# A vision block on one core: the inverse transform as cosine and sine part for half the tokens in plain fp32, and new orders on four engines

## The chip, the cores and the metric

One Trainium2 chip, one of its eight cores. The kernel is a hand-written program of five instruction streams (TensorE, VectorE, ScalarE, GpSimd, SyncE) that meet at semaphores. The metric is the device time of one execution in microseconds, the median over several runs.

## What is computed

The reference, cut to what matters, for 64 images of 196 tokens and 192 channels:

```python
h = tok(x, W, b)                         # 16x16x3 patches, one matmul
h = h + attn(layernorm(h))
h = h + ffn(layernorm(h))
# attn: circular mixing of the tokens, per head
z_star = softmax(x @ W_A, over tokens)   # 12 heads
roll   = z_star[:, :, (j - i) % N] / N
out    = (roll @ (x @ W_V)) @ W_proj + b_proj
# ffn: soft slots, 8 experts of 4 slots
D, C = softmax(logits, over tokens), softmax(logits, over slots)
Y    = C @ (gelu((D.T @ Xn) @ W_down + b_down) @ W_up + b_up)
```

The roll is a circular correlation, so the kernel does it in frequency space: a discrete Fourier transform of the normed tokens by matrix, products with the heads' coefficients, and an inverse transform by matrix.

## The kernel before

Images go in sixteen quads of four. Step s of the main loop does three things at once: the attention of quad s, the feed-forward part of quad s-1, and the norm and forward transform of quad s+1; beside them TensorE embeds up to seven tiles of 128 patch rows (`tile(t)`, lines 676, 689 and `embed`), for quads further on. `tiles_of_steps` hands out the tiles: full steps have seven, step 4 has six, steps 5, 6 and 11 have four, step 12 and later none. In steps 12 to 15 `keep_warm` puts three idle products in their places 0, 5 and 6. A first stage embeds the first tiles and splits the weights; a last stage finishes quad 15.

For one image i of quad s the attention goes: `values` (TensorE; twelve fp32r matmuls, since each operand is split in a rounded high part and a low part, and high x high, high x low, low x high are summed) into bank V; `products` with the coefficients (VectorE, line 745); `spectra_sums` (GpSimd, line 449); the split of u in `u_high` (ScalarE, line 541) and `u_low` (VectorE, line 752); `inverse` (TensorE, twelve fp32r matmuls of 196 columns into bank I, for 2 channel halves x 2 parts x 3 products); the split of the result in `mixed` (ScalarE, line 547) and `mixed_low` (VectorE, line 758), both out of bank I; `project` (TensorE) into bank J; `residual` (VectorE, line 768, with the statistics at line 773). Bank I is one buffer: the next inverse waits until `mixed_low` has read it. All matmuls are recorded at line 980 (helper `mm`), transposes at lines of their own (1042 is `turn_soft` of z_n, the start of a step in this document; 1133 is `turn_dispatch`, 1155 `turn_combine`, 1109 `turn_units`).

The forward transform works on half the tokens: `halves_sums` on GpSimd makes sums and differences of the two token halves, and `forward` needs four plain fp32 matmuls of 98 columns per image.

The order of the work is written out by hand, one list per engine (`step` in each stream). Every engine takes its list strictly in order, so a wait holds up all that stands behind it. SyncE's list (`LOADS`, `MOVES`, `store`) loads pixels, copies the embedded rows `h_rows` into the quads' tiles `h` once a group of rows is done, and stores results.

The weights are split in the first stage by `split_weights` (VectorE, lines 843 and 846): w_v, w_p and the inverse table `inv`.

## Time and profile before

| | us |
|---|---|
| runs of the kernel before: median (lowest, highest) of 3 | 698.33 (696.85, 701.32) |
| the profiled execution | 696.37 |
| its span, first to last instruction | 694.5 |
| TensorE busy in the span | 641.3 |
| VectorE busy | 509.1 |
| ScalarE busy | 368.5 |
| GpSimd busy | 293.0 |

The profiled execution is one of its own; sums of durations are made against it. Busy time of TensorE includes the modelled end of pipelined matmuls, so the distance from one matmul's start to the next says what one costs in a row of them. PE is TensorE, PEld its weight loads, DVE VectorE, ACT ScalarE, POOL GpSimd, SP SyncE.

### The profile page before, as it was taken

To read this page: it belongs to the slowest core of one execution; us is meant where nothing else is said; L and a number is where in the kernel's file an instruction comes from. 1 tells how busy PE (TensorE), PEld (TensorE's weight loads), DVE (VectorE), ACT (ScalarE), POOL (GpSimd) and SP (SyncE) were. 2 spreads that over 40 slices of the span, in tenths; PEclk is the share of its full clock that TensorE was granted. 3 is DMA by queue.
4 is the path that set the end of the run, shared out by engine and by line. 5 is a ranking of instruction groups with operands and counts; after the bars stand their busy time and mean duration, and the time that the engine had idled before them with its cause. 6 is when DMAs were issued, how large, how long until landed. Compare 5 with 4: busy or idle time off the path is not lost.

```text
span 694.5 us, 17053 instructions
## 1 busy us (share of the span) xinstructions
PE 641.3 (92%) x6476; PEld 596.1 (86%) x6476; DVE 509.1 (73%) x1393; ACT 368.5 (53%) x881; POOL 293.0 (42%) x297
## 2 busy tenths in 40 slices
PE   3977799999999999999999999999998898989975
PEld 3966799999999998989999999999997787878864
DVE  2646496879788778888887978878785959585742
ACT  0003144546556575757564656557566757575532
POOL 0005072726434453636361734455362727272310
PEclk9999999999999999999999999999999999999998
DMA  9969745442727264037155361820202011010111
GB/s 239 276 153 193 142 97 123 90 93 70 155 58 160 67 141 95 3 78 153 42 107 118 87 124 38 181 70 2 60 9 51 25 39 34 1 37 2 36 36 36
DMA packets 64060, 61.12 MB, mean 88 GB/s; under 512 B 5547, under 2 KB 63724, under 8 KB 63852
## 3 DMA queue, kind: packets, MB, share of 16 engines
q1 hardware_dynamic: 57874, 54.47, 35.5%
q10 hardware_dynamic: 6106, 5.57, 3.0%
q8 instruction: 52, 0.85, 0.6%
q14 instruction: 28, 0.23, 0.1%
HBM read 40.75 MB, written 9.63 MB: 73 GB/s over the span
## 4 chain that ended last, share of the span: by engine, by line
PE 66%; issue 14%; POOL 7%; DVE 6%; ACT 2%; DMA 2%; SPq 1%; ACTq 1%; POOLq 0%; DVEq 0%
PE bank L980 62%; POOL spec_lo L442 2%; PE bank L1109 2%; POOL sm L454 2%; POOL sm L425 1%; POOL u_spec L449 1%; DVE u_spec_lo L752 1%; DVE c_n L818 1%; DMA x_raw<-in_x 1%; DMA h<-h_rows 1%; DVE sm L723 1%; ACT xln L500 1%; PE bank L1155 1%; SPq L364 1%; DVE x_t L676 1%
## 5 line engine op out<-in xcount | busy, mean ns | idle before, releaser
L980 PE MATMUL bank<-w_tok,x_t 128*128 128x192 f32 x1356 | 246.9, 333 | 22.8 <-DVE x_t L676 17.9
L980 PEld LDWEIGHTS bank<-w_tok,x_t 128*128 128x128 f32 x1356 | 222.2, 193 | 31.7 <-DMA b_tok<-in_tok_b 11.6
L449 POOL TENSOR_TENSOR u_spec<-v_own,v_cross 98x384 f32<-98x384 f32 x64 | 64.2, 1003 | 124.0 <-DVE v_cross L745 124.0
L454 POOL TENSOR_TENSOR sm<-sm,halves 98x16 f32<-98x16 f32 x16 | 46.6, 2911 | 135.1 <-DVE sm L784 135.1
L676 DVE STREAM_TRANSPOSE x_t<-x_raw 128x768 f32<-128x768 f32 x98 | 93.3, 962 | 12.5 <-DMA x_raw<-in_x 12.5
L442 POOL TENSOR_TENSOR spec_lo<-spec,spec_hi 96x392 fp32r<-96x392 f32 x64 | 75.0, 1172 | 18.7 <-ACT spec_hi L511 18.7
L500 ACT ACTIVATE xln<-h,sm 98x192 f32<-98x192 f32 x128 | 59.5, 538 | 40.4 <-DVE sm L723 40.4
L980 PE MATMUL bank<-w_p_hi,mix_t_hi 96*98 96x192 f32 (+1 forms) x256 | 66.8, 261 | 6.1 <-DVE mix_t_lo L758 6.1
L980 PE MATMUL bank<-w_v_hi,spec_hi 96*98 96x192 f32 x256 | 69.2, 270 | 0.0
L980 PE MATMUL bank<-inv_hi,u_spec_hi 98*96 98x196 f32 x256 | 68.4, 267 | 0.1
L689 DVE TENSOR_TENSOR h_rows<-bank,b_tok 128x192 f32<-128x192 f32 x98 | 34.1, 348 | 45.5 <-PE bank L980 45.5
L556 ACT ACTIVATE xn<-h_rows,sm 98x192 f32<-98x192 f32 x128 | 61.1, 541 | 8.5 <-DVE sm L794 8.5
L980 PE MATMUL bank<-w_p_hi,mix_t_lo 96*98 96x192 f32 x256 | 65.0, 254 | 0.0
L980 PE MATMUL bank<-inv_hi,u_spec_lo 98*96 98x196 f32 x256 | 64.8, 253 | 0.0
L980 PE MATMUL bank<-inv_lo,u_spec_hi 98*96 98x196 f32 x256 | 64.8, 253 | 0.0
L980 PE MATMUL bank<-w_v_hi,spec_lo 96*98 96x192 f32 x256 | 64.7, 253 | 0.0
L980 PE MATMUL bank<-w_v_lo,spec_hi 96*98 96x192 f32 x256 | 64.5, 252 | 0.0
L980 PE MATMUL bank<-w_p_lo,mix_t_hi 96*98 96x192 f32 (+1 forms) x256 | 64.4, 252 | 0.0
L768 DVE TENSOR_TENSOR h_rows<-bank,h 98x384 f32<-98x384 f32 x64 | 34.9, 545 | 30.3 <-PE bank L980 30.2
L980 PE MATMUL bank<-pack,sumdif 98*96 98x98 f32 x512 | 55.4, 251 | 0.4 <-POOL sumdif L434 0.2
L433 POOL TENSOR_TENSOR sumdif<-xln 98x192 f32<-98x192 f32 x64 | 40.7, 637 | 28.2 <-ACT xln L500 28.2
L980 PEld LDWEIGHTS bank<-pack,sumdif 98*96 98x96 f32 x512 | 49.4, 163 | 2.7 <-issue 1.4
(122 smaller groups left out, 1438.5 us busy)
## 6 DMA issues: line engine op xcount, KB each, us to landing
x_raw<-in_x SPq DMA_DIRECT2D x192, 168.0 KB, 5.6
out<-h_rows SPq DMA_DIRECT2D x32, 294.0 KB
h<-h_rows SPq DMA_DIRECT2D x114, 73.5 KB
x_raw<-in_x SPq DMA_DIRECT2D x16, 96.0 KB, 7.4
x_raw<-in_x ACTq DMA_DIRECT2D x16, 96.0 KB, 7.7
pack<-in_pack ACTq DMA_DIRECT2D x1, 1198.0 KB
x_raw<-in_x SPq DMA_DIRECT2D x16, 72.0 KB, 6.3
x_raw<-in_x ACTq DMA_DIRECT2D x16, 72.0 KB, 6.6
```

Of the source, the lines that this page charges most:

```text
L364: engine.dma_start(h[quad % 3][at * GRID:(at + count) * GRID, c, i, :], src[r0:r0 + count, :, :]).then_inc(done, 16)
L433: nc.gpsimd.tensor_tensor(sumdif[i][:, 0, :], a[:, 0, :], a[:, 1, :], ALU.add)
L442: nc.gpsimd.tensor_tensor(lo[:, :, :], spec[i][:, :, :], hi[:, :, :].bitcast(F32), ALU.subtract).then_inc(s_spec_lo, 1)
L449: nc.gpsimd.tensor_tensor(u_spec[i % 2][:, :, :], v_own[i % 2][:, :, :], v_cross[i % 2][:, :, :], ALU.add).then_inc(s_u, 1)
L454: nc.gpsimd.tensor_tensor(sm2[:, 5:7, :, :], sm2[:, 2:4, :, :], halves[0:HALF, :, :, :], ALU.pow).then_inc(s_root, 1)
L500: last = nc.scalar.activation(xln[i][:, c, :], h[k % 3][:, c, i, :], ACT.Identity, bias=sm[:, 4, c, i:i + 1], scale=sm[:, 1, c, i:i + 1])
L556: last = nc.scalar.activation(xn[:, i, c, :], h1[:, c, q * QI + i, :], ACT.Identity, bias=sm2[:, 4, c, i:i + 1], scale=sm2[:, 1, c, i:i + 1])
L676: nc.vector.transpose(x_t[n % XT][:, :, :, :].rearrange("p c u t -> p u c t"), x_raw[s][:, :, :, w * PIX:(w + 1) * PIX]).then_inc(s_turn, 1)
L689: nc.vector.tensor_tensor(dst[:, j, :], src[:, 0:DIM], b_tok[:, :], ALU.add).then_inc(s_rows, 1)
L768: nc.vector.tensor_tensor(h1[:, :, q * QI + i, :], J[0:HALF, 0:2 * DIM].rearrange("p (c d) -> p c d", c=2), h[k % 3][:, :, i, :], ALU.add) ...
L980: return nc.tensor.matmul(dst, lhsT, rhs, start=start, stop=stop, **kw)
L1109: last = nc.tensor.transpose(F[i % 2][0:CH, at:at + HALF], xn[:, i, c, s * CH:(s + 1) * CH], ident[0:HALF, 0:HALF])
```

## The change

The token axis of the transform tables is shifted by half a token, so that every cosine row is even and every sine row odd about the middle of the 196 tokens. `inverse` then makes the cosine part and the sine part for the first 98 tokens only: four plain fp32 matmuls of 98 columns on the unsplit u. `u_high`, `u_low` and the split of the inverse table go. ScalarE copies the sine part out of the bank (`mixed_sine`); VectorE adds it to the cosine part for the first half of the tokens and subtracts it, written in reverse, for the second (`mixed_sums`), into a new tile `mix`. `mixed` and `mixed_low` read `mix` in place of the bank. The next inverse waits for `mixed_sums` in place of `mixed_low`; `inverse` itself waits for `spectra_sums`. The four engines' lists are reordered; SyncE's is not. The diff, its unchanged lines cut and the indentation shortened (the four lists in the order GpSimd, ScalarE, VectorE, TensorE):

```diff
 def tables():
...
-j = np.arange(HALF)[:, None]
...
+j = np.arange(HALF)[:, None] + 0.5
...
 def cos_sin(tokens, cos_k, sin_k):
...
-even_s[:, 0] = (-1.0) ** j[:, 0]
+even_s[:, 0] = (-1.0) ** np.arange(HALF)
...
-inv_c, inv_s = cos_sin(t[None], k[:, None], k[:, None])
+inv_c, inv_s = cos_sin(t[None] + 0.5, k[:, None], k[:, None])
...
-inv_parts = sb_parts("inv", [HALF, 2, TOK])
...
-u_parts = [sb_parts(f"u_spec{i}", [HALF, 2, DIM]) for i in range(2)]
+sine = [sb(f"sine{i}", [CH, 2, HALF]) for i in range(2)]
+mix = [sb(f"mix{i}", [CH, 2, TOK]) for i in range(2)]
...
 def spectra_sums(k, i):
...
-    after(pool, s_u_lo, b - 1)
+    after(pool, s_E, b - 1)
...
+    on(spectra_low, s, 2)
+    on(spectra_low, s, 3)
     on(spectra_sums, s, 0)
-    on(spectra_low, s, 2)
+    on(rstd, s + 1)
     on(spectra_sums, s, 1)
-    on(spectra_low, s, 3)
-    on(rstd, s + 1)
     on(spectra_sums, s, 2)
     on(halves_sums, s + 1, 0)
     on(halves_sums, s + 1, 1)
+    on(halves_sums, s + 1, 2)
     on(spectra_sums, s, 3)
-    on(halves_sums, s + 1, 2)
     on(halves_sums, s + 1, 3)
     on(spectra_low, s + 1, 0)
+    on(roots, s)
     on(spectra_low, s + 1, 1)
-    on(roots, s)
...
-def u_high(k, i):
+def mixed_sine(k, i):
...
-    act.wait_ge(s_u, b + 1)
-    after(act, s_E, b - 1)
-    nc.scalar.copy(u_parts[i % 2][0][:, :, :], u_spec[i % 2][:, :, :]).then_inc(s_u_hi, 1)
+    act.wait_ge(s_E, b + 1)
+    after(act, s_ms, b - 1)
+    odd = I[0:CH, 0:2 * TOK].rearrange("p (s c t) -> p s c t", s=2, c=2)[:, :, 1, :]
+    nc.scalar.copy(sine[i % 2][:, :, :], odd).then_inc(s_sine, 1)
...
 def mixed(k, i):
...
-    act.wait_ge(s_E, b + 1)
+    act.wait_ge(s_ms, b + 1)
...
-    nc.scalar.copy(mix_parts[i % 2][0][0:CH, :, :], two_halves(I, CH, TOK)).then_inc(s_mix, 1)
+    nc.scalar.copy(mix_parts[i % 2][0][0:CH, :, :], mix[i % 2][:, :, :]).then_inc(s_mix, 1)
...
     on(unit, s - 1, 1)
     on(unit, s - 1, 2)
     on(unit_evac, s - 1, 0)
+    on(unit_evac, s - 1, 1)
     on(unit, s - 1, 3)
-    on(unit_evac, s - 1, 1)
-    on(u_high, s, 0)
+    on(mixed_sine, s, 0)
     on(unit_evac, s - 1, 2)
     on(unit_evac, s - 1, 3)
+    on(mixed, s, 0)
+    on(normed, s + 1, 0)
     on(logits_copy, s - 1)
-    on(u_high, s, 1)
-    on(mixed, s, 0)
+    on(normed, s + 1, 1)
+    on(mixed_sine, s, 1)
     on(dispatch_exp, s - 1)
+    on(combine_exp, s - 1)
+    on(normed, s + 1, 2)
+    on(mixed, s, 1)
     on(dispatch_evac, s - 1)
-    on(normed, s + 1, 0)
-    on(normed, s + 1, 1)
-    on(u_high, s, 2)
-    on(combine_exp, s - 1)
-    on(mixed, s, 1)
-    on(normed, s + 1, 2)
     on(normed, s + 1, 3)
-    on(u_high, s, 3)
+    on(mixed_sine, s, 2)
+    on(spectra, s + 1, 0)
+    on(spectra, s + 1, 1)
+    on(mixed, s, 2)
     on(combine_evac, s - 1)
-    on(spectra, s + 1, 0)
+    on(spectra, s + 1, 2)
+    on(mixed_sine, s, 3)
     on(slots_evac, s - 1)
-    on(mixed, s, 2)
-    on(spectra, s + 1, 1)
+    on(spectra, s + 1, 3)
+    on(mixed, s, 3)
     on(gelu, s - 1)
-    on(mixed, s, 3)
-    on(spectra, s + 1, 2)
-    on(spectra, s + 1, 3)
-    on(y_evac, s - 1)
     on(heads_evac, s + 1)
     on(heads_turned, s + 1)
+    on(y_evac, s - 1)
     on(heads_exp, s + 1)
...
-def u_low(k, i):
-    dve.wait_ge(s_u_hi, k * QI + i + 1)
-    hi, lo = u_parts[i % 2]
-    nc.vector.tensor_tensor(lo[:, :, :], u_spec[i % 2][:, :, :], hi[:, :, :].bitcast(F32),
-                            ALU.subtract).then_inc(s_u_lo, 1)
+def mixed_sums(k, i):
...
+    b = k * QI + i
+    dve.wait_ge(s_sine, b + 1)
+    after(dve, s_mix_lo, b - 1)
+    even = I[0:CH, 0:2 * TOK].rearrange("p (s c t) -> p s c t", s=2, c=2)[:, :, 0, :]
+    odd = sine[i % 2][:, :, :]
+    nc.vector.tensor_tensor(mix[i % 2][:, :, 0:HALF], even, odd, ALU.add)
+    nc.vector.tensor_tensor(mix[i % 2][:, :, HALF:TOK][:, :, ::-1], even, odd, ALU.subtract).then_inc(s_ms, 1)
...
 def mixed_low(k, i):
...
-    nc.vector.tensor_tensor(lo[0:CH, :, :], I[0:CH, 0:2 * TOK].rearrange("p (c k) -> p c k", c=2),
-                            hi[0:CH, :, :].bitcast(F32), ALU.subtract).then_inc(s_mix_lo, 1)
+    nc.vector.tensor_tensor(lo[0:CH, :, :], mix[i % 2][:, :, :], hi[0:CH, :, :].bitcast(F32),
+                            ALU.subtract).then_inc(s_mix_lo, 1)
...
 def split_weights():
-    whole = ((w_v, w_v_parts), (w_p, w_p_parts), (inv, inv_parts))
+    whole = ((w_v, w_v_parts), (w_p, w_p_parts))
...
-    dve.wait_ge(s_parts, 3)
+    dve.wait_ge(s_parts, 2)
...
+    on(output, s - 2, 2)
     on(unit_scale, s - 1)
     tile(turn, 0)
-    tile(turn, 1)
-    on(output, s - 2, 2)
-    on(products, s, 0)
     on(output, s - 2, 3)
-    tile(turn, 2)
-    tile(rows, 0)
-    on(products, s, 1)
     on(norm_stats, s + 1, 0)
     on(norm_stats, s + 1, 1)
-    on(u_low, s, 0)
+    on(products, s, 0)
     on(norm_stats, s + 1, 2)
+    tile(turn, 1)
+    tile(rows, 0)
     on(norm_stats, s + 1, 3)
+    on(norm_moments, s + 1)
+    on(products, s, 1)
+    tile(turn, 2)
     tile(rows, 1)
-    on(norm_moments, s + 1)
+    on(mixed_sums, s, 0)
+    on(norm_shift, s + 1)
+    on(mixed_low, s, 0)
+    tile(turn, 3)
+    tile(rows, 2)
+    on(products, s, 2)
     on(slot_max, s - 1)
-    on(products, s, 2)
-    on(mixed_low, s, 0)
+    on(combine_sub, s - 1)
+    on(mixed_sums, s, 1)
     on(slot_recip, s - 1)
-    on(norm_shift, s + 1)
-    on(u_low, s, 1)
-    tile(rows, 2)
-    on(combine_sub, s - 1)
-    tile(turn, 3)
+    tile(turn, 4)
+    on(residual, s, 0)
     on(products, s, 3)
-    on(u_low, s, 2)
+    on(mixed_low, s, 1)
+    tile(turn, 5)
     on(combine_norm, s - 1)
     on(slot_inputs, s - 1)
-    on(mixed_low, s, 1)
-    on(residual, s, 0)
+    on(mixed_sums, s, 2)
+    on(residual, s, 1)
+    on(mixed_low, s, 2)
+    tile(turn, 6)
     tile(rows, 3)
-    tile(turn, 4)
-    on(u_low, s, 3)
-    on(mixed_low, s, 2)
-    on(residual, s, 1)
-    tile(turn, 5)
+    on(mixed_sums, s, 3)
     on(residual, s, 2)
     on(mixed_low, s, 3)
     on(hidden_blocks, s - 1)
     tile(rows, 4)
-    tile(turn, 6)
     on(residual, s, 3)
     on(unit_moments, s)
     tile(rows, 5)
+    on(head_max, s + 1)
+    on(head_norm, s + 1)
     on(output, s - 1, 0)
-    on(head_max, s + 1)
     on(output, s - 1, 1)
-    on(head_norm, s + 1)
     tile(rows, 6)
...
 def values(k, i):
...
-        pe.wait_ge(s_parts, 6)
+        pe.wait_ge(s_parts, 4)
...
 def inverse(k, i):
...
-    pe.wait_ge(s_u_lo, b + 1)
-    after(pe, s_mix_lo, b)
+    pe.wait_ge(s_u, b + 1)
+    after(pe, s_ms, b)
...
+    dst = I[0:CH, 0:2 * TOK].rearrange("p (s c t) -> p s c t", s=2, c=2)
...
-            last = mm_parts(I[0:CH, s * TOK:(s + 1) * TOK],
-                            [part[:, c, s * CH:(s + 1) * CH] for part in u_parts[i % 2]],
-                            [part[:, c, :] for part in inv_parts], start=(c == 0), stop=(c == 1))
+            last = mm(dst[:, s, c, :], u_spec[i % 2][:, c, s * CH:(s + 1) * CH], inv[:, c, 0:HALF])
...
 def combine(k):
...
-        pe.wait_ge(s_mix_lo, QI * (k + 2))
+        pe.wait_ge(s_ms, QI * (k + 2))
...
     on(head_coefs, s)
     tile(0)
     on(turn_units, s - 1, 0)
+    on(turn_units, s - 1, 1)
     on(values, s, 1)
-    on(turn_units, s - 1, 1)
+    on(inverse, s, 0)
     on(turn_units, s - 1, 2)
     tile(1)
     on(turn_units, s - 1, 3)
     on(values, s, 2)
+    tile(2)
     on(logits, s - 1)
-    on(inverse, s, 0)
+    on(inverse, s, 1)
     on(turn_logits, s - 1)
-    tile(2)
+    on(project, s, 0)
+    tile(3)
+    on(values, s, 3)
     on(turn_dispatch, s - 1)
-    on(values, s, 3)
-    on(project, s, 0)
-    on(inverse, s, 1)
+    on(inverse, s, 2)
+    on(forward, s + 1, 0)
+    on(forward, s + 1, 1)
     on(slot_inputs, s - 1)
-    tile(3)
-    on(forward, s + 1, 0)
+    on(project, s, 1)
     on(turn_combine, s - 1)
-    on(forward, s + 1, 1)
     on(turn_slots, s - 1)
-    on(inverse, s, 2)
-    on(project, s, 1)
-    on(expert_down, s - 1)
     on(forward, s + 1, 2)
     on(inverse, s, 3)
+    on(forward, s + 1, 3)
     on(project, s, 2)
-    on(forward, s + 1, 3)
+    on(expert_down, s - 1)
     tile(4)
+    on(heads, s + 1)
     on(project, s, 3)
+    on(turn_heads, s + 1)
+    tile(5)
     on(expert_up, s - 1)
-    on(heads, s + 1)
-    tile(5)
-    on(turn_heads, s + 1)
+    on(head_tokens, s + 1)
     on(combine, s - 1)
-    on(head_tokens, s + 1)
     tile(6)
```

## Rows read from the trace of the kernel before

**Rows 1.** The page, part 1: busy us, share of the span, instructions.

```profile
PE 641.3 (92%) x6476; PEld 596.1 (86%) x6476; DVE 509.1 (73%) x1393; ACT 368.5 (53%) x881; POOL 293.0 (42%) x297
```

**Rows 2.** Busy time by stretch (start:end in us), columns in the first line.

```profile
core 0: us, PE busy (x) PEld busy (x) DVE busy (x) ACT busy (x) POOL busy (x), PEclk, DMA share, GB/s
66.00:70.00 4.00, 4.00 (x28) 3.03 (x28) 1.08 (x2) 0.00 (x0) 0.00 (x0) 0.64 0.98 191
...
269.49:304.23 34.74, 33.58 (x370) 31.06 (x369) 29.29 (x82) 22.84 (x55) 17.80 (x18) 1.00 0.16 37
417.11:456.18 39.07, 39.07 (x405) 36.88 (x404) 32.07 (x88) 23.05 (x55) 18.18 (x18) 1.00 0.49 106
495.25:531.98 36.73, 33.62 (x371) 30.96 (x368) 28.90 (x84) 23.05 (x55) 17.85 (x18) 1.00 0.13 31
567.46:602.92 35.46, 32.09 (x357) 29.22 (x356) 24.77 (x75) 22.86 (x55) 18.11 (x18) 1.00 0.10 25
638.39:670.00 31.61, 27.80 (x303) 24.98 (x301) 20.59 (x58) 13.87 (x34) 9.46 (x7) 1.00 0.07 21
```

**Rows 3.** Timeline of TensorE in a full step: start us, duration us, then what.

```profile
435.52 2.22 PE L980 MATMUL bank<-w_tok,x_t 128*128 128x192 f32 x12
437.57 0.85 PE L980 MATMUL bank<-pack,sumdif 98*96 98x98 f32 x8
...
442.70 0.31 PE L980 MATMUL bank<-inv_hi,u_spec_hi 98*96 98x196 f32 x1
...
443.84 0.26 PE L980 MATMUL bank<-w_p_hi,mix_t_hi 96*98 96x192 f32 x1
...
444.93 0.85 PE L980 MATMUL bank<-pack,sumdif 98*96 98x98 f32 x8
445.61 2.14 PE L980 MATMUL bank<-w_tok,x_t 128*128 128x192 f32 x12
```

**Rows 4.** Waits in step 13 (567.46 to 602.92): us in total, times, longest.

```profile
PE bank L1155 <- DVE c_n L818: 1.2, 1, 1.2
PE bank L980 <- DVE mix_t_lo L758: 1.1, 1, 1.1
...
PE bank L1133 <- ACT d_e L570: 0.8, 1, 0.8
```

**Rows 5.** Groups by line and shape: busy us, mean ns of one | idle before.

```profile
L689 DVE TENSOR_TENSOR h_rows<-bank,b_tok 128x192 f32<-128x192 f32 x98 | 34.1, 348 | 45.5 <-PE bank L980 45.5
L697 DVE BATCH_NORM_STATS2 st<-h 98x6 f32<-98x192 f32 x128 | 36.1, 344 | 0.2 <-DMA h<-h_rows 0.2
L500 ACT ACTIVATE xln<-h,sm 98x192 f32<-98x192 f32 x128 | 59.5, 538 | 40.4 <-DVE sm L723 40.4
L541 ACT CAST u_spec_hi<-u_spec 98x384 fp32r<-98x384 f32 x64 | 32.5, 508 | 4.5 <-POOL u_spec L449 4.5
L515 ACT COPY zh<-bank 128x196 f32<-128x196 f32 x16 | 5.2, 322 | 16.4 <-PE bank L980 16.4
```

**Rows 6.** Timeline of VectorE in the first stage, split_weights and the transpose behind it.

```profile
60.91 0.75 DVE L843 CAST inv_hi<-pack 98x392 fp32r<-98x392 f32 x1
61.70 0.82 DVE L846 TENSOR_TENSOR w_v_lo<-xn,w_v_hi 96x384 fp32r<-96x384 f32 x1
...
63.31 1.38 DVE L846 TENSOR_TENSOR inv_lo<-pack,inv_hi 98x392 fp32r<-98x392 f32 x1
64.62 0.96 DVE L676 STREAM_TRANSPOSE x_t<-x_raw 128x768 f32<-128x768 f32 x1
```

**Rows 7.** Timeline of TensorE in the same stretch; idle time before in brackets.

```profile
65.88 3.00 PE L980 MATMUL bank<-w_tok,x_t 128*128 128x192 f32 x12 [1.80 <-DVE h_rows L689]
```

**Rows 8.** Three VectorE tiles by name: duration ns min/median/max, first and last start.

```profile
L752 DVE TENSOR_TENSOR u_spec_lo<-u_spec,u_spec_hi x64: 514/545/1259, 88.8 to 656.6; 98x384 fp32r<-98x384 f32 x64
...
L758 DVE TENSOR_TENSOR mix_t_lo<-bank,mix_t_hi x64: 543/550/564, 92.3 to 662.0; 96x392 fp32r<-96x392 f32 x64
...
L818 DVE TENSOR_TENSOR c_n<-c_s,c_m x16: 425/1095/1098, 133.2 to 681.0; 98x256 f32<-98x256 f32 x16
```

**Rows 9.** Waits over the whole span: us in total, times, longest.

```profile
DVE mix_t_lo L758 <- ACT mix_t_hi L547: 10.9, 14, 1.7
```

More of the change, by code:

```diff
@@ L297, in build @@
         s_u = sem("s_u")
-        s_u_hi = sem("s_u_hi")
-        s_u_lo = sem("s_u_lo")
         s_E = sem("s_E")
+        s_sine = sem("s_sine")
+        s_ms = sem("s_ms")
         s_mix = sem("s_mix")
```

## The prediction

> **What bounds the kernel now.** I read the page's busy shares first [rows 1]: TensorE 92%, VectorE 73%, ScalarE 53%, GpSimd 42%. A share over the whole span hides stages, so the next view is busy time by stretch, one stretch per step of the main loop [rows 2]. A step runs from one transpose of z_n (turn_soft) to the next. There are three kinds. In the full steps, which embed seven tiles (1 to 3 and 7 to 10; 417.11 to 456.18 stands for them), TensorE is busy for all of 39.07 us while VectorE is busy for 32.07. Step 4 has one tile less and I count it with them: eight. There TensorE sets the period, and only fewer or shorter matmuls help. In the steps with fewer tiles (5 and 6, 11, 12 to 14) TensorE waits: 34.74 us with 33.58 busy, 36.73 with 33.62, 35.46 with 32.09. The waits of such a step are serial hand-overs, not load [rows 4]: TensorE waited 1.2 us for c_n, 1.1 for mix_t_lo, 0.8 for d_e. All three are one matmul group standing right behind the group that feeds its producer, with no tile in between. So order matters in these steps and matmul length in the others.
>
> **The change part by part.** *Inverse.* Twelve fp32r matmuls of 196 columns become four plain fp32 ones of 98 columns, each on record as two instructions. Their form (98x96 stationary, 98 moving columns, fp32, eight instructions per image) is that of the forward transform, so its duration is measured. From the first matmul of an inverse to the first of the next group is 443.84 - 442.70 = 1.14 us; a forward takes 445.61 - 444.93 = 0.68 [rows 3]. The saving is 0.46 per image, 1.84 per step. If nothing else waits, a full step takes 39.07 - 1.84 = 37.23.
>
> *VectorE.* Per image u_low goes (median 0.545), mixed_low changes from one PSUM and one SBUF input (0.550) to two SBUF inputs, which is u_low's kind (0.545) [rows 8], and two sums of 96x196 come, one input in PSUM; the nearest row is the 128x192 add out of PSUM, 0.348 [rows 5]. Balance: 2 x 0.348 + 0.545 - 0.545 - 0.550 = +0.15 per image, +0.6 per step: 32.7 busy in 37.2. No row shows a write in reverse; between 0.348 and the 1.1 of the slowest 256-column two-input operation [rows 8] I take 0.348, since the shape is nearest.
>
> *ScalarE.* u_high (0.508) goes, a 196-column copy out of PSUM comes (0.322) [rows 5]: -0.19 per image. At 23.05 of 39.07 busy it bounds nothing by load. GpSimd keeps its operations.
>
> *New hand-overs.* An image now goes inverse, ScalarE copy, VectorE sums, ScalarE rounding, VectorE low part, project: 0.32 + 0.62 + 0.48 + 0.55, about 2.1 us with the hops, where it was 1.1; in front of the inverse the rounding and low part of u (1.1 us) go. What covers it is the order. I laid the new TensorE order end to end (groups as in [rows 3], a tile 437.57 - 435.52 = 2.05) and set VectorE and ScalarE in theirs against it, from the step's start. Between the end of an inverse and its project stand 7.4, 7.6, 5.7 and 5.0 us of other matmuls, so projects seldom wait. VectorE is tied with TensorE in two places: products 0, which now stands behind one transpose, two outputs and two norm_stats, ends near 4.9 where values 1 wants its bank at 4.9; and from products 3 (values 3 ends near 18.6) to mixed_low 2 (near 25.1, project 2 due at 25.1) VectorE never rests, so turn_slots, inverse 3 and project 2 each stand within 0.15 of waiting. I allow 0.3 for the two: a full step saves 1.5. Eight of them: 12.0. Step 0 has no feed-forward work beside it and saves 1.5 by the same count.
>
> *Light steps.* Four tiles less make the floor of steps 12 to 14 39.07 - 1.84 - 4 x 2.05 = 29.0. The new order puts inverse 1, turn_logits, project 0 and values 3 where turn_dispatch waited for d_e, both forwards, slot_inputs and project 1 in front of turn_combine, and expert_down and heads between project 2 and project 3. My count leaves one wait of 0.65 (project 3 behind residual 2 and mixed_low 3) and ends at 30.0; with 0.9 for what it misses, 30.9: 4.6 saved in each, 13.8. Steps 5 and 6 (three tiles less) come to 32.6 with 0.7 of waiting at values 2: 2.1 each, 4.2. Step 11 has neither tiles nor fillers at its end, and the chain from heads to z_n stays: 3.2. Step 15 and the last stage (638.39 to 670 in [rows 2]) hold 31.61 - 27.80 = 3.8 of TensorE waits; by the same count residual 3 comes 3.0 earlier, and in the tail combine_sub and combine_exp, moved ahead, give 0.5: 3.5. The chain through roots and units behind residual 3 is not touched.
>
> *Start.* split_weights loses the rounding and the low part of inv, 0.79 and 1.31 us from start to start [rows 6]; the transpose behind them is what TensorE stood 1.80 us for [rows 7]. All 1.8 goes: what is late next are the spectra of image 3 and the landing of the next pixels, both later than the tile that moves up. Behind that idle time the granted clock was 0.64 for 4 us (66 to 70 us in [rows 2]), a loss of 1.4 us between the levels 1.2 and 2.4 GHz, which should go with the idle time. Bounds 1.8 and 3.2; I take 2.8.
>
> *DMA.* No transfer changes its size. SyncE's copies of h wait for rows 3 of a step, which VectorE now does later in its order, and norm_stats reads them a step on, now earlier in the order. So far it waited 0.2 us for them in all [rows 5], so I take nothing; if that cover goes, each us of lateness stalls VectorE once in each of the six steps behind a finished row group.
>
> Sum: 2.8 + 1.5 + 12.0 + 4.2 + 3.2 + 13.8 + 3.5 = 41.0. The profiled execution took 696.37 (span 694.5), so 655.4. It lay 2.0 below the median of the three runs, 698.33; I add 0.6 of that and say 656.
>
> **The rivals.** *One: only the matmuls shorten.* The waits of the light steps last as long as before because they are chains between engines, and the new hand-overs take back what the order gives. Then 1.84 in each of nine TensorE-bound steps and 1.8 at the start: 18.4, about 678. For it: a shorter matmul does not shorten a wait. Against: each of the three waits of [rows 4] gets other matmuls in front.
>
> *Two: mixed_low is held up by GpSimd.* The trace has the mechanism: u_low with two SBUF inputs went from 0.545 to 1.259 at worst, c_n from 0.425 to a median of 1.095, while mixed_low with one PSUM input stayed at 0.543 to 0.564 [rows 8]. If mixed_low 1 and 2, in the stretch where VectorE never rests, are each held for 0.71, the step loses 1.4 less the 0.3 allowed: 1.1 in 15 steps, 16 us, 672. For it: mixed_low 1 stands right behind products 3, which also releases spectra_sums on GpSimd. Against: VectorE is then there first, and half of u_low's calls ran undisturbed beside the same GpSimd load.
>
> The Trainium skill ("SBUF — State Buffer", Who interferes with whom) says that a VectorE instruction with two SBUF inputs and a GpSimd instruction that reads SBUF take a shared port in turn, the later one blocking fully. The trace agrees as to who is slowed: mixed_low with its PSUM input never was. By that rule the change's new mixed_low is exposed and its old one was not, which speaks against it; u_low, equally exposed, leaves.
>
> *Three, slower: VectorE waits for ScalarE at every hand-over.* VectorE now waits for ScalarE eight times a step (four sines, four roundings), and each stands in one queue with pairs of 192-column activations, 2 x 0.538 [rows 5]. If every one meets such a pair, 32.7 + 8 x 1.08 = 41.3, which is 2.3 over the present full step; it decides from 0.8 us per wait on. Eight full steps +18, steps 5, 6 and 11 +9 together (29.29, 29.29 and 28.90 busy [rows 2], and the same 0.6 and 8.6), the others unchanged, the start and the tail -6: about 717. Against: today's hand-over of this kind cost 10.9 us in all for 64 of them, 1.7 at most [rows 9].
>
> That the change does not do what it says is hardly open: the new inverse has the form of a measured row.
>
> **How the numbers follow.** Forecast 0.66, own range 643 to 668 (the low end is the floor with few waits: a full step at 37.23, steps 12 to 14 near 29.5; the high end nearly doubles every wait that I allow). Rival one 0.13, rival two 0.12, rival three 0.05, and 0.04 that VectorE's ties eat nearly all and the time stays. The range 643 to 678 takes in rivals one and two and leaves out some 0.18. About 1% is what a measurement of this kernel can tell from no change; faster by more than that: 0.91, within: 0.04, slower: 0.05.
>
> **What would show it.** Right: inverses of eight instructions 0.68 long; full steps of 37.2 to 37.8 with TensorE busy throughout; steps 12 to 14 of 30 to 31.5; no idle before the tile at 64 us and a clock near 1.00 behind it; VectorE near 33 in a full step. Wrong: TensorE waits for v_cross, mix or mix_t_lo of over 1 us in full steps; mixed_low at a mean over 0.8 (rival two); VectorE waiting over 0.5 us per call for sine or mix_t_hi (rival three); light steps still at 34 to 35 (rival one).

## The result and the profile after

The kernel after takes 669.54 us, median of 4 runs (666.47 to 670.54), beside 699.07 us for the kernel before in the same session (696.85 to 701.32): ratio 0.956, 95% interval 0.953 to 0.960. The profiled execution took 668.57 with a span of 666.7, so 27.8 of span were saved where the forecast's terms add up to 41.0.

The page of after, part 1, answers to [rows 1]:

```profile
PE 618.1 (93%) x6220; PEld 574.2 (86%) x6220; DVE 508.8 (76%) x1455; ACT 356.3 (53%) x881; POOL 281.4 (42%) x297
```

The shares look like before. The stages don't. Busy time by stretch of after, the columns and the order of the stretches as in [rows 2] (start of the run, step 5, a full step, step 11, step 13, and step 15 with the last stage, here to the end of the span):

```profile
66.00:70.00 4.00, 3.40 (x31) 2.76 (x32) 1.32 (x3) 1.22 (x4) 2.76 (x3) 1.00 0.94 192
...
263.30:297.09 33.79, 31.94 (x353) 29.33 (x352) 29.14 (x87) 22.08 (x55) 17.34 (x19) 1.00 0.17 37
409.42:447.73 38.31, 37.60 (x390) 35.23 (x388) 31.98 (x93) 22.39 (x55) 17.36 (x19) 1.00 0.50 106
486.05:520.38 34.33, 31.62 (x355) 29.31 (x352) 28.09 (x87) 22.18 (x55) 14.93 (x18) 1.00 0.14 31
552.43:582.77 30.34, 29.73 (x341) 27.52 (x340) 25.28 (x79) 21.64 (x55) 17.42 (x19) 1.00 0.13 32
613.12:666.70 53.58, 41.75 (x432) 35.16 (x429) 27.36 (x80) 24.02 (x58) 9.29 (x8) 0.93 0.13 35
```

Step 13 fell from 35.46 to 30.34, as forecast. The full step fell from 39.07 to 38.31 only, and TensorE, which never rested in it before, now rests 38.31 - 37.60 = 0.71. So the matmuls got shorter and a new wait took part of it. The operations themselves cost what the forecast said. TensorE's timeline of after, a forward transform, an inverse and the next project (start, duration):

```profile
434.17 0.84 PE L986 MATMUL bank<-pack,u_spec 98*96 98x98 f32 x8
434.85 0.84 PE L986 MATMUL bank<-pack,sumdif 98*96 98x98 f32 x8
```

From start to start the inverse takes 0.68 (1.14 in [rows 3]). Groups by line of after (busy us, mean ns | idle before):

```profile
L764 DVE TENSOR_TENSOR mix_t_lo<-mix,mix_t_hi 96x392 fp32r<-96x392 f32 x64 | 35.6, 557 | 5.7 <-ACT mix_t_hi L549 5.7
...
L759 DVE TENSOR_TENSOR mix<-bank,sine 96x196 f32<-96x196 f32 x64 | 22.1, 345 | 0.0
L758 DVE TENSOR_TENSOR mix<-bank,sine 96x196 f32<-96x196 f32 x64 | 22.0, 344 | 1.8 <-ACT sine L543 1.8
```

The sums take 0.344 and 0.345 (0.348 assumed), and the write in reverse, the second of the two, costs nothing. mixed_low takes 0.557 (0.545 assumed), and VectorE waits 5.7 us in all for ScalarE's rounding, 1.8 for the sine part. What TensorE waits for is another thing, the first line of its waits before and after (us in total, times, longest):

```profile
PE bank L980 <- DVE x_t L676: 17.9, 4, 11.6
```

```profile
PE bank L986 <- DVE x_t L678: 28.7, 15, 11.7
```

x_t is the transposed pixels of a tile, and the wait that recurs in the steps is that for tile 0, the first tile of a step. What stands in front of its transpose on VectorE is unit_scale, three small operations of 98x8 (it turns the roots, GpSimd's operation of 2.9 us at a step's end, into the scale of the units). Before and after, one tile of VectorE by name (duration ns min/median/max):

```profile
L789 DVE SCALAR_TENSOR_TENSOR sm<-sm x16: 155/156/167, 115.1 to 669.4; 98x8 f32<-98x8 f32 x16
...
L794 DVE SCALAR_TENSOR_TENSOR sm<-sm x16: 166/166/167, 115.5 to 669.8; 98x8 f32<-98x8 f32 x16
```

```profile
L795 DVE SCALAR_TENSOR_TENSOR sm<-sm x16: 156/404/993, 112.1 to 642.8; 98x8 f32<-98x8 f32 x16
L798 DVE RECIPROCAL sm<-sm x16: 202/203/204, 113.1 to 643.0; 98x8 f32<-98x8 f32 x16
L800 DVE SCALAR_TENSOR_TENSOR sm<-sm x16: 166/699/702, 113.3 to 643.3; 98x8 f32<-98x8 f32 x16
```

The first and the last have medians of 404 and 699 ns and take up to 993 and 702; before, the same two had medians of 156 and 166 ns and never took more than 167. The timelines of step 9 of after show why, first GpSimd, then VectorE, then TensorE:

```profile
405.63 2.92 POOL L455 TENSOR_TENSOR sm<-sm,halves 98x16 f32<-98x16 f32 x1 [10.35 <-DVE sm L790]
408.51 3.02 POOL L443 TENSOR_TENSOR spec_lo<-spec,spec_hi 96x392 fp32r<-96x392 f32 x3
```

```profile
410.36 0.22 DVE L795 SCALAR_TENSOR_TENSOR sm<-sm 98x8 f32<-98x8 f32 x1
410.61 0.20 DVE L798 RECIPROCAL sm<-sm 98x8 f32<-98x8 f32 x1
410.85 0.70 DVE L800 SCALAR_TENSOR_TENSOR sm<-sm 98x8 f32<-98x8 f32 x1
411.47 0.96 DVE L678 STREAM_TRANSPOSE x_t<-x_raw 128x768 f32<-128x768 f32 x1
```

```profile
412.58 2.19 PE L986 MATMUL bank<-w_tok,x_t 128*128 128x192 f32 x12 [0.71 <-DVE x_t L678]
```

Before, GpSimd and VectorE at the same place:

```profile
412.33 2.91 POOL L454 TENSOR_TENSOR sm<-sm,halves 98x16 f32<-98x16 f32 x1 [8.42 <-DVE sm L784]
421.38 1.00 POOL L449 TENSOR_TENSOR u_spec<-v_own,v_cross 98x384 f32<-98x384 f32 x1 [6.14 <-DVE v_cross L745]
```

```profile
417.58 0.16 DVE L789 SCALAR_TENSOR_TENSOR sm<-sm 98x8 f32<-98x8 f32 x1
...
418.01 0.17 DVE L794 SCALAR_TENSOR_TENSOR sm<-sm 98x8 f32<-98x8 f32 x1
```

In the list before, GpSimd ended a step with roots, and spectra_sums came next, which waits for the next step's products: beside unit_scale GpSimd stood still. In the new list three spectra_low follow the roots (image 1 of the same step and images 2 and 3 from the head of the next), and they run from 408.51 to 411.53, just while VectorE does unit_scale. L800 ends when that row ends. From here on an operation of VectorE that takes longer than it does alone, and ends with an operation of GpSimd, is called held.

### The profile page after: what moved, and what is told of

It reads as the page before. It is cut to its first block, busy times and chain, and to the rows that moved or that the text cites. A ratio compares the mean times of both kernels' runs of the same rounds, so it can differ in the third digit from the quotient of the medians.

```text
span 666.7 us, 16665 instructions
## 1 busy us (share of the span) xinstructions
PE 618.1 (93%) x6220; PEld 574.2 (86%) x6220; DVE 508.8 (76%) x1455; ACT 356.3 (53%) x881; POOL 281.4 (42%) x297
## 4 chain that ended last, share of the span: by engine, by line
PE 71%; DVE 14%; issue 5%; ACT 4%; DMA 3%; POOL 2%; SPq 1%; ACTq 1%; DVEq 0%; POOLq 0%
PE bank L986 65%; PE bank L1114 3%; DMA x_raw<-in_x 3%; DVE h_rows L843 3%; DVE x_t L678 3%; ACT L524 1%; DVE h_rows L691 1%; SPq L380 1%; DVE h_rows L774 1%; ACT z_e L524 1%; DVE st L779 1%; DVE sm L795 1%; DVE st L699 1%; PE bank L1131 1%; DVE z_n L736 1%
## 5 line engine op out<-in xcount | busy, mean ns | idle before, releaser
L986 PE MATMUL bank<-w_tok,x_t 128*128 128x192 f32 x1356 | 252.0, 338 | 31.7 <-DVE x_t L678 28.7
L986 PEld LDWEIGHTS bank<-w_tok,x_t 128*128 128x128 f32 x1356 | 226.2, 196 | 39.2 <-issue 19.0
L450 POOL TENSOR_TENSOR u_spec<-v_own,v_cross 98x384 f32<-98x384 f32 x64 | 68.0, 1062 | 125.7 <-DVE v_cross L747 125.7
L501 ACT ACTIVATE xln<-h,sm 98x192 f32<-98x192 f32 x128 | 62.5, 539 | 38.9 <-DVE sm L725 38.8
L443 POOL TENSOR_TENSOR spec_lo<-spec,spec_hi 96x392 fp32r<-96x392 f32 x64 | 65.8, 1048 | 0.0
L986 PE MATMUL bank<-pack,u_spec 98*96 98x98 f32 x512 | 55.1, 250 | 0.2 <-DVE mix L759 0.2
L986 PEld LDWEIGHTS bank<-w_p_hi,mix_t_hi 96*98 96x98 f32 (+1 forms) x256 | 42.1, 164 | 14.4 <-DVE mix_t_lo L764 7.3
L986 PEld LDWEIGHTS bank<-pack,u_spec 98*96 98x96 f32 x512 | 49.0, 163 | 5.1 <-issue 5.1
L986 PE MATMUL bank<-pack,sumdif 98*96 98x98 f32 x512 | 51.6, 248 | 0.4 <-POOL sumdif L435 0.2
L549 ACT CAST mix_t_hi<-mix 96x392 fp32r<-96x392 f32 x64 | 33.0, 516 | 29.9 <-DVE mix L759 29.3
```

What stands on the lines that cost most here:

```text
L443: nc.gpsimd.tensor_tensor(lo[:, :, :], spec[i][:, :, :], hi[:, :, :].bitcast(F32), ALU.subtract).then_inc(s_spec_lo, 1)
L450: nc.gpsimd.tensor_tensor(u_spec[i % 2][:, :, :], v_own[i % 2][:, :, :], v_cross[i % 2][:, :, :], ALU.add).then_inc(s_u, 1)
L501: last = nc.scalar.activation(xln[i][:, c, :], h[k % 3][:, c, i, :], ACT.Identity, bias=sm[:, 4, c, i:i + 1], scale=sm[:, 1, c, i:i + 1])
L549: nc.scalar.copy(mix_parts[i % 2][0][0:CH, :, :], mix[i % 2][:, :, :]).then_inc(s_mix, 1)
L986: return nc.tensor.matmul(dst, lhsT, rhs, start=start, stop=stop, **kw)
```

## The experiments

Theory A: VectorE's unit_scale is held by those three GpSimd operations, and tile 0 is late behind it. Theory B: VectorE is simply too full. Theory C: VectorE's 1.15 us wait for the exponential at a step's end makes it late.

**Place on VectorE.** In VectorE's list, output 2 of quad s-2 goes behind tile 0's transpose (e1); or outputs 0 and 1 go back between the head operations (e4).

```diff
-on(output, s - 2, 2)
 on(unit_scale, s - 1)
 tile(turn, 0)
+on(output, s - 2, 2)
```

> The changed kernel with one move in VectorE's list: output 2 of quad s-2 behind the transpose of tile 0 in place of ahead of unit_scale. Theory A (TensorE stands 0.71 us in a full step for the transpose of tile 0, because that stands behind rows 6, output 2 and a slowed unit_scale): the transpose comes 0.46 us earlier, the wait falls from 0.71 to about 0.25, a full step from 38.31 to about 37.85, and the eleven steps with a tile 0 give about 5 us: near 664.5. Theory B (VectorE is simply full: 32.0 busy of 38.3, and a wait taken away in one place comes back in another): full steps stay at 38.3, 669 to 670. Theory C (the 1.15 us that VectorE idles for heads_exp push the whole end of its list): no change either, 669 to 670.

669.46 us, ratio 0.957 (0.955 to 0.960): no gain where A said 664.5. The first operation of unit_scale came earlier and was held longer (its median rose from 404 to 682 ns): the operation moved away had only filled time in which unit_scale was kept out. So the miss agrees with the hold of theory A, but alone it doesn't rule out theory B.

```diff
-on(head_max, s + 1)
-on(head_norm, s + 1)
 on(output, s - 1, 0)
+on(head_max, s + 1)
 on(output, s - 1, 1)
+on(head_norm, s + 1)
```

> The changed kernel with outputs 0 and 1 of quad s-1 back between head_max and head_norm as in the kernel before, so that VectorE has work while ScalarE does heads_exp. Theory A: rows 6 waits for tile 6 all the same, so nothing behind it moves: 669 to 670, full steps 38.3. Theory C: VectorE's 1.15 us of idle time shrink by 0.5 or more and the transpose of tile 0 comes that much earlier: full steps near 37.8, about 664. Theory B: no change.

668.5 us, 0.954 (0.953 to 0.956): no gain that can be told from noise, full steps 38.3. Ahead of step 9 the 1.15 us are gone, but 1.64 us of waiting for TensorE stand ahead of output 0 instead; and z_n (L736), in ten of its sixteen calls now beside a low part, has a median of 0.58 where it had 0.32. So e4 doesn't decide on theory C: what came earlier was held elsewhere. e2 decides: there the 1.15 us stand as in after, and the full step is 37.67.

**GpSimd's order.** All four low parts go ahead of the roots (e2); e3 is e1 and e2 together.

```diff
-on(spectra_low, s, 2)
-on(spectra_low, s, 3)
 on(spectra_sums, s, 0)
...
 on(spectra_low, s + 1, 0)
-on(roots, s)
 on(spectra_low, s + 1, 1)
+on(spectra_low, s + 1, 2)
+on(spectra_low, s + 1, 3)
+on(roots, s)
```

> The changed kernel with one move in GpSimd's list: all four spectra_low of quad s+1 ahead of roots, so that none runs beside unit_scale. Theory A: the two slow instructions of unit_scale (medians 0.404 and 0.699, at worst 0.99) go back to about 0.16, the transpose of tile 0 comes 0.55 us earlier in the usual full step and 1.3 earlier in steps 1, 5, 6 and 7: about 8 us in all, near 661.5; unless the low parts of images 2 and 3, which now run beside mixed_low 2 and 3, slow those. Theory B: full steps stay at 38.3, 669 to 670. Theory C: no change, 669 to 670.

> Both moves at once. Theory A: no idle time of TensorE ahead of tile 0, full steps of 37.3 to 37.5, 9 to 10 us less than the changed kernel: near 660. Theory B: 669 to 670, the idle time moved to another matmul of the full step. Theory C: 669 to 670.

e2: 656.26 us, 0.938 (0.936 to 0.941). e3: 655.71, 0.937 (0.933 to 0.940), which can't be told from e2. Thirteen us less than after, by moving three entries of GpSimd's list, with the same work; theory A had said 8 for it. Steps 5 and 9 of e2:

```profile
259.92:292.35 32.43, 31.94 (x353) 29.33 (x352) 27.87 (x87) 22.08 (x55) 17.70 (x19) 1.00 0.17 39
400.27:437.94 37.67, 37.56 (x390) 35.18 (x388) 31.36 (x93) 22.44 (x55) 17.44 (x18) 1.00 0.52 108
```

```profile
L795 DVE SCALAR_TENSOR_TENSOR sm<-sm x16: 156/158/169, 111.8 to 632.0; 98x8 f32<-98x8 f32 x16
...
L800 DVE SCALAR_TENSOR_TENSOR sm<-sm x16: 166/168/168, 112.3 to 632.4; 98x8 f32<-98x8 f32 x16
```

The full step has 0.11 of rest where after had 0.71, and L795 and L800 are back at medians of 158 and 168 ns. Theory B falls: the same VectorE work fits. The moved low parts do slow mixed_low, as the expectation feared (mean 0.602, at worst 1.235, where after had 0.557 and 0.848), but TensorE waits for it 4.5 us in all, in e2 as in after.

**Overlap or place?** After's list, with one wait added (e8); or only image 1's low part ahead of the roots (e6).

```diff
 on(roots, s)
+if 0 <= s < QUADS - 1:
+    pool.wait_ge(s_unit, s + 1)
 on(spectra_low, s + 1, 1)
```

> The kernel after with one wait added on GpSimd: after the roots it waits until VectorE has finished unit_scale of the same step before it begins the three low parts that stand behind it. Their place in the list is unchanged. Theory A (VectorE's eight small operations are held because GpSimd works beside them, not because of where the low parts stand): unit_scale's operations fall back to 0.17 us each, TensorE's idle time ahead of its first tile of the step goes from 0.71 to under 0.2, full steps 37.4 to 37.9, and the whole 655 to 660; the low parts come 1 to 1.5 us later, which costs nothing as long as the second values have the first image's products and tile 0 ahead of them. Rival (the place: the low parts behind the roots are late for the values): 667 us or more, with TensorE waiting for a low part.

657.07 us, 0.938 (0.935 to 0.942). GpSimd's row now waits for VectorE and comes later, and the kernel is 12 us faster. GpSimd and VectorE of e8 in step 9:

```profile
401.23 2.99 POOL L443 TENSOR_TENSOR spec_lo<-spec,spec_hi 96x392 fp32r<-96x392 f32 x3 [2.49 <-DVE sm L802]
```

```profile
400.56 0.16 DVE L797 SCALAR_TENSOR_TENSOR sm<-sm 98x8 f32<-98x8 f32 x1
...
400.99 0.17 DVE L802 SCALAR_TENSOR_TENSOR sm<-sm 98x8 f32<-98x8 f32 x1
```

So it is the overlap, not the place.

```diff
 on(spectra_low, s + 1, 0)
+on(spectra_low, s + 1, 1)
 on(roots, s)
-on(spectra_low, s + 1, 1)
```

> The kernel after with one entry of GpSimd's list moved: the low part of image 1 goes back ahead of the roots, so that two low parts and not three follow behind the roots. Theory A (VectorE's unit_scale is held for as long as the row of low parts lasts that begins with the roots' end): one low part of 1 us less in that row, so the row ends 1 us earlier while the roots come 1 us later; the roots' end and so unit_scale's own start are 1 us later too, the row then ends at the same moment as now, and the time stays within 3 us of the 669 of the kernel after. If instead it is the count of low parts beside unit_scale that prices it: a third to a half of the 13 us that moving all of them gave, so 663 to 665. Rival (the roots are late, and any work moved ahead of them costs): above 672.

663.85 us, 0.949 (0.946 to 0.952): six of the thirteen, as the count of low parts would have it, but not for that reason. My reason for "within 3 us" was wrong too. The roots did not come later, since GpSimd idles ahead of them anyway (10.35 us in after's row above, until VectorE's L790), and the low part fits there. The row ended 1 us earlier instead: full steps 37.77, while steps 1, 5 and 7 (38.75, 33.78, 39.14), where VectorE comes earlier, kept their loss.

**How long the hold lasts.** Each low part is cut into two operations of half the size (e10).

```diff
-nc.gpsimd.tensor_tensor(lo[:, :, :], ...)
+nc.gpsimd.tensor_tensor(lo[:, 0, :], ...)
+nc.gpsimd.tensor_tensor(lo[:, 1, :], ...)
```

> The kernel after with each low part of the forward spectra on GpSimd cut into two operations of half the size, in the same place. Theory A (VectorE's operation waits for the end of the one GpSimd operation that runs, about 1.0 us here, and goes ahead at the boundary): unit_scale's second operation, 0.70 us now, ends at the next boundary of 0.5 us, so its median falls below 0.5 and the maximum of the first below 0.6; TensorE's idle time ahead of its first tile of a full step falls from 0.71 to 0.2 to 0.5; 658 to 666 in all, if the halves cost GpSimd no more than 0.2 us per pair. Rival (VectorE is held until GpSimd's whole row of low parts ends): medians unchanged or longer, 668 to 673.

662.35 us, 0.945 (0.942 to 0.948). GpSimd and VectorE of e10 in step 9:

```profile
404.45 0.60 POOL L444 TENSOR_TENSOR spec_lo<-spec,spec_hi 96x196 fp32r<-96x196 f32 x1
405.02 0.59 POOL L443 TENSOR_TENSOR spec_lo<-spec,spec_hi 96x196 fp32r<-96x196 f32 x1
405.58 0.59 POOL L444 TENSOR_TENSOR spec_lo<-spec,spec_hi 96x196 fp32r<-96x196 f32 x1
```

```profile
404.58 0.50 DVE L796 SCALAR_TENSOR_TENSOR sm<-sm 98x8 f32<-98x8 f32 x1
405.12 0.20 DVE L799 RECIPROCAL sm<-sm 98x8 f32<-98x8 f32 x1
405.35 0.29 DVE L801 SCALAR_TENSOR_TENSOR sm<-sm 98x8 f32<-98x8 f32 x1
```

Each held operation ends within 0.03 of the end of the GpSimd operation that it runs beside (405.08 against 405.05, 405.64 against 405.61), with the next one already queued. So VectorE waits for one operation, not for the row, and each of the two can wait once. TensorE's rest in the full step fell by 0.13 only (0.71 to 0.58, outside the 0.2 to 0.5 expected), which is what the two lost together: 0.22 + 0.70 against 0.50 + 0.29. The larger gain lies in steps 1 and 5 to 7 (1.85 to 1.00 of rest in step 5), where both used to be held (0.98 and 0.70 in step 5).

**Which operations are held.** unit_scale's two SCALAR_TENSOR_TENSOR become products with a constant, one operand each (e9), or reciprocals (e11). The second of the two:

```diff
-nc.vector.scalar_tensor_tensor(sm2[:, 4, :, :], sm2[:, 0, :, :], -1.0, sm2[:, 1, :, :], ...)
+nc.vector.tensor_scalar(sm2[:, 4, :, :], sm2[:, 0, :, :], -1.0, None, ALU.mult)   # e9
+nc.vector.reciprocal(sm2[:, 4, :, :], sm2[:, 1, :, :])                            # e11
```

> The kernel after, every list unchanged, with unit_scale's two operations that read two tiles of SBUF replaced by operations of the same size that read one (a product with a constant), and the reciprocal between them left; it leaves out the added and the multiplied second operand of unit_scale, so the units' scale is not the reference's. Theory A (what holds VectorE is having two operands in SBUF while GpSimd works: the reciprocal, with one operand, takes 203 ns beside GpSimd and alone): both operations fall to 0.15 to 0.25 us with GpSimd's three low parts beside them, full steps 37.4 to 37.9, and 655 to 660 in all. Rival (any small operation of VectorE is late there, because of the waits on the roots and of the two semaphores between): the two stay at 0.4 to 0.7 us, 667 to 671.

668.47 us, 0.954 (0.952 to 0.956): missed. With one operand the two are held just as long. e9:

```profile
L795 DVE TENSOR_SCALAR sm<-sm x16: 161/406/997, 113.0 to 645.5; 98x8 f32<-98x8 f32 x16
L797 DVE RECIPROCAL sm<-sm x16: 202/203/203, 114.1 to 645.7; 98x8 f32<-98x8 f32 x16
L799 DVE TENSOR_SCALAR sm<-sm x16: 172/700/703, 114.3 to 646.0; 98x8 f32<-98x8 f32 x16
```

> The kernel after, every list unchanged, with unit_scale's two SCALAR_TENSOR_TENSOR operations replaced by two more reciprocals of the same 98x8 shape, one behind the other through the same two waits; it leaves out the second operands, so the units' scale is not the reference's. The run before it showed that a product with a constant, which reads one tile, is held as long as the two it replaced, and that the reciprocal between them is not (203 ns beside GpSimd and alone). Theory A (the form of the operation decides: some forms on SBUF go through what GpSimd occupies, the reciprocal does not): all three at 0.20 to 0.25 us with GpSimd's three low parts beside them, TensorE idle ahead of its first tile of a full step under 0.2, full steps 37.4 to 37.9, and 655 to 660 in all. Rival (the place in VectorE's list, or the semaphores between the three, make them late, whatever they are): 0.4 to 0.7 us in the first and the last, 666 to 671.

655.47 us, 0.936 (0.933 to 0.938). Same places, same waits, and three low parts still beside them (GpSimd's row in step 9 runs from 399.65 to 402.67, these from 401.50 to 402.16). e11:

```profile
L795 DVE RECIPROCAL sm<-sm x16: 191/193/204, 112.0 to 631.7; 98x8 f32<-98x8 f32 x16
L797 DVE RECIPROCAL sm<-sm x16: 202/203/204, 112.2 to 631.9; 98x8 f32<-98x8 f32 x16
L799 DVE RECIPROCAL sm<-sm x16: 202/203/204, 112.5 to 632.1; 98x8 f32<-98x8 f32 x16
```

So the form of the operation decides beside these low parts: SCALAR_TENSOR_TENSOR from two SBUF tiles and TENSOR_SCALAR from one are held, RECIPROCAL is not. The Trainium skill ("SBUF — State Buffer", Who interferes with whom) has both kinds: two SBUF inputs contend with GpSimd's reads, and tensor_scalar can also take the shared pair, in a mode with two ports. The trace agrees with the first by 0.70 against 0.17 us; that e9's operations ran in such a mode no row here shows. What GpSimd runs decides as well: z_n, a TENSOR_SCALAR of 128x196, begins in after while the roots still run (408.35 against their end at 408.55 in step 9) and takes the 0.32 it takes alone, but 0.58 to 0.60 beside a low part (e4).

**The order alone.** The new arithmetic in the lists of the kernel before (e5); mixed_sine and mixed_sums take the old places of mixed and mixed_low, which come one entry later (mixed_low of image 0 two). For one image, against the list before:

```diff
 # ScalarE, image 1
-on(mixed, s, 1)
+on(mixed_sine, s, 1)
 on(normed, s + 1, 2)
+on(mixed, s, 1)
```

> The new arithmetic (cosine and sine part in plain fp32, the mixed features' low part on VectorE) with every engine's list in the order of the kernel before: the copy of the sine part takes the old place of the copy of the high part and that copy comes one entry later; the sums take the old place of the low part and it comes one entry later. Theory A (the arithmetic gives about 1.8 us in each of the fifteen and more steps that TensorE bounds, the order gives the rest, mostly in the four light steps, and GpSimd's row of low parts takes some of it back): 676 to 684 us, full steps 37.2 to 38.0, steps 13 and 14 within 0.8 of the 35.5 they had before. Rival (the order costs more than it gives, so that the arithmetic alone is faster than the change): below 667 us, full steps under 37.3. Second rival (the two additional hand-overs per image between ScalarE and VectorE need the new order): above 690 us, with TensorE waiting over 1 us per call for the mixed features' low part.

680.23 us, 0.974 (0.970 to 0.979). A full step and step 13 of e5, and TensorE's first wait in step 13:

```profile
403.26:440.79 37.53, 37.53 (x390) 35.35 (x388) 32.26 (x92) 22.34 (x55) 17.20 (x18) 1.00 0.50 110
549.41:583.61 34.20, 30.96 (x342) 27.68 (x341) 24.11 (x79) 22.23 (x55) 17.18 (x18) 1.00 0.10 26
```

```profile
PE bank L986 <- DVE mix_t_lo L764: 2.3, 4, 1.1
```

The arithmetic alone saves 19 of the 30 us, and in the full steps it is 0.78 better than the change, with no rest at all. The light steps missed their expectation (within 0.8 of 35.5): step 13 is 1.3 below, and step 14 took 38.00 at a granted clock of 0.87. The new order gives 3.85 in step 13 (34.20 to 30.35) and takes back 0.78 in each full step, 0.64 of it by the hold (e2 has 37.67).

**The start.** After, with the split of the inverse table left in VectorE's first work (e7); nothing reads its results.

```diff
-whole = ((w_v, w_v_parts), (w_p, w_p_parts))
+whole = ((w_v, w_v_parts), (w_p, w_p_parts), (inv, inv_parts))
```

> The kernel after with the split of the table of the inverse transform left in VectorE's first work (one copy and one subtraction over it, whose results nothing reads). It prices the term of the start. Theory A (the forecast's term of 2.8 us was right, and the 1.2 us seen between the two profiles is the profile's own scatter of the first 60 us): the stage up to the first step is 1.6 to 3.2 us longer than in a profile of the kernel after of the same length before it, the idle time ahead of the tile that follows the first forward transform is back at 1.5 to 2 us, and the whole is 671 to 673. Rival (something else ended the start, the split was hidden): under 0.5 us, 668 to 670.

670.03 us, 0.958 (0.956 to 0.960): not to be told from after. The first step starts 0.93 later than in after, between the two expectations. Yet the wait is back. TensorE, e7 and then after:

```profile
62.09 1.53 PE L987 MATMUL bank<-pack,sumdif 98*96 98x98 f32 x16
65.43 3.74 PE L987 MATMUL bank<-w_tok,x_t 128*128 128x192 f32 x12 [1.81 <-DVE h_rows L692]
```

```profile
45.04 3.71 PE L986 MATMUL bank<-w_tok,x_t 128*128 128x192 f32 x12 [2.98 <-DVE x_t L678]
...
64.38 1.53 PE L986 MATMUL bank<-pack,sumdif 98*96 98x98 f32 x16
66.13 2.22 PE L986 MATMUL bank<-w_tok,x_t 128*128 128x192 f32 x12 [0.23 <-DVE h_rows L691]
```

In e7 the tile behind the wait runs at a granted clock of 0.66 (65 to 70 us) and takes 3.74. After has neither there, and its clock from 66 to 70 is 1.00; but an earlier tile, at 45.04, takes 3.71 behind 2.98 of rest for pixels, with a mean granted clock of 0.59 from 44 to 48 (1.00 is 2.4 GHz; part of the stretch ran at 1.2). From that forward transform to the first step the stage did get shorter by the forecast's size, 18.68 before (62.54 to 81.22), 18.86 in e7, 15.64 in after. The 1.8 us that came in front of it are mostly the other slow tile. In eight of the eleven profiles without the split one such tile stands between 44 and 55 us, in three none does. Their first steps start at 77.4 to 81.0, median 79.7, against 81.22 and 80.95 with the split: some 1.4 saved, from two profiles with the split and with an overlap of the two groups. Why the slow tile comes where it does, no run shows.

## Why the prediction was right or wrong

The time, 669.5, lies within the whole range (643 to 678), faster as forecast, but 13 above the forecast of 656 and above the forecast's own range (643 to 668), nearest to rival two. That the range took it in is owed to the rivals, not to the sum. Term by term, in span, worked out from the starts of the steps; e2 is the change without the hold:

| term | forecast | after | e2 |
|---|---|---|---|
| start | 2.8 | 1.2 | 1.4 |
| step 0 | 1.5 | 2.0 | 2.1 |
| eight full steps | 12.0 | 5.1 | 11.6 |
| steps 5 and 6 | 4.2 | 0.8 | 4.6 |
| step 11 | 3.2 | 2.4 | 3.0 |
| steps 12 to 14 | 13.8 | 13.7 | 11.9 |
| step 15 and last stage | 3.5 | 2.5 | 4.1 |
| sum | 41.0 | 27.8 | 38.7 |

(In step 12 the granted clock is 0.95 in after, 0.90 in e2 and 1.00 in e3, and the step takes 32.05, 33.95 and 30.92: the 1.9 between after and e2 goes with the clock. The same holds for the last row, where after has 0.93 and e2 0.98; and of the 3.8 between them in steps 5 and 6, 1.0 lies in step 6 of after, at 0.95.)

*The step that failed* is the allowance of 0.3 for VectorE's ties in the full steps, and with it the 0.7 in steps 5 and 6: unit_scale and the wait for tile 0 behind it have no term in the prediction. The mechanism stood in the prediction, as rival two, but I put it where the arithmetic changed, at mixed_low, and took GpSimd as unchanged ("GpSimd keeps its operations"). Its list was changed: three low parts moved to where GpSimd had stood still beside unit_scale. Those two operations rose from 158 and 166 ns to means of 525 and 665, and in the full steps the wait stood at tile 0, not at products 0.

*Rival two* named 672, nearer to the measured time than the forecast, by the right mechanism at the wrong place: mixed_low has a mean of 0.557, far under the 0.8 that was its mark. What its mechanism cost is 13 us between the medians (e2, e8), against 16 claimed; that the two are near is luck. Between the two profiles e2 saves 6.5 in the full steps, 3.8 in steps 5 and 6 and 0.6 in step 11; less the 1.0 of the clock, the hold is worth about 10 there. What the rest is no run shows; the granted clock of after's four runs is 0.982 to 0.989, of e2's 0.986 to 0.994.

*Rival one* falls for the change: step 13 is 30.3, not 35.5. e5 is near to what it described, at 680 beside its 678: the arithmetic without the effect of the order.

*Rival three* falls: VectorE waits 5.7 us in 64 for the rounding and 1.8 for the sine part, under 0.1 per call.

*The inverse* is right (0.68, and 37.53 for a full step in e5 against the floor of 37.23). *VectorE's sums and low part* are right one by one; the balance of +0.6 per step is not (31.98 busy in the full step of after with some 0.6 of hold in it, 31.36 in e2, 32.07 in [rows 2]). I had taken the median of u_low, 0.545, where its mean over the 64 calls was 0.648 with the held ones in it, and c_n, which I did not count, fell from a mean of 1.018 to 0.716.

*The light steps* are right in steps 13 and 14 (30.35 each, 30.9 forecast); the sum of 13.7 against 13.8 is in part luck, since step 12 lost over 1 us at its lower clock. *Step 11* came out smaller by 0.8, of which e2 gets 0.6 back. *The last stage* came out smaller by 1.0 in after and larger by 0.6 in e2, but not for the hold: e1, which has the hold, gains 4.1 there too, at a granted clock of 0.98 like e2, and e8, without the hold, gains 1.1 at 0.91. *The start* was right in its mechanism and over-sized: the idle time and the slow tile behind it went, and in most profiles a slow tile came at another place.

## What to carry to other kernels

When lists are reordered, lay the engines' timelines side by side for each small VectorE operation that TensorE waits behind, and ask what GpSimd will run then: an operation of 0.17 us can cost the rest of a 1.0 us neighbour, and two in a row can each cost one. Judge a move on VectorE only with that hold out of the way: in e1 and e4 it ate what the move gave. Put such GpSimd work where that engine idles ahead of a wait (10 us were free here) or behind a wait on the short VectorE work; both gave the same 12 to 13 us here. Cost an operation that other engines slow by its mean over all calls, not by its median.

## What the runs showed of the hardware

A hold ends with the GpSimd operation that runs, even when more are queued: each held call of unit_scale's two operations in after, e9 and e10 ends 0.02 to 0.03 us behind the end of a low part. The form of a 98x8 VectorE operation decides whether it is held: RECIPROCAL took 203 ns alone and beside GpSimd's low parts, TENSOR_SCALAR with one SBUF input up to 997 beside them, 161 at the shortest. The GpSimd operation decides too: the roots held no z_n (323 ns), a low part did (582 ns in the median of e4). A write in reverse along the innermost axis cost VectorE nothing (345 against 344 ns). And removing an idle stretch of TensorE ahead of 66 us did not by itself remove the low granted clock from the first stage: in eight of eleven profiles without that stretch it showed up behind another wait, at 44 to 55 us, and in three not at all.
